# Expert products stored from GpSimd's queue, and the expert stage begun eight steps later

## The edit

The stores of expert products leave SyncE's program and are issued by GpSimd, in a loop of their own ahead of the gathers. The pairs take steps 88 to 183, where they took 80 to 175. A head's maxima are turned one step later, and its products three steps later.

```diff
--- before.py
+++ after.py
@@ -70,7 +70,7 @@
 LAG = 28
 BLOCKS = HEADS * QT * 2
 STEPS = BLOCKS + LAG
-PAIRS_FROM, PAIR_STEPS = 80, 96
+PAIRS_FROM, PAIR_STEPS = 88, 96
 PAIRS_TO = PAIRS_FROM + PAIR_STEPS
 XBUFS, WBUFS, CORNERS = 8, 5, 4
 SHARED_AT = 6
@@ -96,13 +96,13 @@
 def numbered_units():
 
     units = {}
-    for step in range(STEPS + 2):
+    for step in range(STEPS + 6):
         if step < BLOCKS:
             for b in range(BATCH):
                 units["scores", step, b] = len(units)
-        if step % 16 == 1 and 0 < step // 16 <= HEADS:
+        if step % 16 == 2 and 0 < step // 16 <= HEADS:
             units["maxima", step // 16 - 1] = len(units)
-        if (step - LAG) % 16 == 1 and step - LAG > 16:
+        if (step - LAG) % 16 == 4 and step - LAG > 16:
             units["products", (step - LAG) // 16 - 1] = len(units)
     return units
 
@@ -483,11 +483,6 @@
                     sp.wait_ge(mxT_psum, p - XBUFS + 1)
                 sp.dma_start(m_x[:, p % XBUFS, :, :], d_xs[p * PW:(p + 1) * PW].rearrange("(p i) d -> p i d", i=2)).then_inc(mx_in[p % XBUFS], 16)
 
-            def store_products(p):
-
-                sp.wait_ge(my_ready, p + 1)
-                sp.dma_start(d_ys[p * PW:(p + 1) * PW].rearrange("(a p) d -> p a d", a=2), m_y[:, p % 4, :, :]).then_inc(my_out[p % 4], 16)
-
             def maxima_rows(n):
 
                 sp.wait_ge(nmT_ready, n + 1)
@@ -522,7 +517,6 @@
                         load_rows(p + XBUFS + 2)
                     if p + WBUFS < PAIRS:
                         load_weights(p + WBUFS)
-                    store_products(p)
             for k in range(4):
                 sp.wait_ge(y_used, 4 * k + 4)
                 sp.wait_ge(fin_ready, k + 1)
@@ -600,6 +594,9 @@
                     pool.wait_ge(y_used, t - YBUFS + 1)
                 pool.indirect_dma_start(ybuf[t % YBUFS][k], None, d_ys, bass.IndirectOffsetOnAxis(ap=slots[:, t, k:k + 1], axis=0)).then_inc(y_in[t % YBUFS], 16)
 
+            for p in range(PAIRS):
+                pool.wait_ge(my_ready, p + 1)
+                pool.dma_start(d_ys[p * PW:(p + 1) * PW].rearrange("(a p) d -> p a d", a=2), m_y[:, p % 4, :, :]).then_inc(my_out[p % 4], 16)
             for k in range(4):
                 pool.wait_ge(my_out[k], 16 * (PAIRS // 4))
             pool.wait_ge(w8_ready, 1)
@@ -1136,9 +1133,9 @@
                         sent += 1
                 if step < BLOCKS:
                     query_scores(step)
-                if step % 16 == 1 and 0 < step // 16 <= HEADS:
+                if step % 16 == 2 and 0 < step // 16 <= HEADS:
                     maxima_turned(step // 16 - 1)
-                if block % 16 == 1 and block > 16:
+                if block % 16 == 4 and block > 16:
                     products_turned(block // 16 - 1)
                 if 2 <= step < 2 + TILES // TB:
                     values(step - 2)
```

## What the kernel has to compute

```python
xn = _layernorm(x)
# attention: 16 heads of width 8
energy = jnp.einsum('bhqd,bhkd->bhqk', q, k) + bias[None]
att = jax.nn.softmax(energy / (scaling * temp), axis=-1)
out = jnp.einsum('bhqk,bhkd->bhqd', att, v) ... @ Wp + bp
# experts: rw (tokens x 64) holds the weights of the 8 chosen ones
expert_out = jax.vmap(lambda g, u, d: (silu(x @ g.T) * (x @ u.T)) @ d.T)(Wg, Wu, Wd)
routed = jnp.einsum('eth,te->th', expert_out, rw)
x = x + attention + routed + shared
```

## Where the time went without the edit

| | |
|---|---|
| median of 3 runs | 1219.13 us |
| the profiled execution | 1216.46 us, span 1214.7 us |
| mean granted TensorE clock | 0.913 |
| busy share of the span: PE, DVE, ACT, POOL | 78%, 78%, 58%, 27% |
| first and last store of expert products issued | 671.0 and 1003.1 us |
| first and last gather of products | 1006.3 and 1185.5 us |

### Profiler output for the unedited kernel

The page is one execution under the profiler, slowest core; times in us unless marked ns, Lnnn a source line. Parts: engine busy times, 40 slices in busy tenths (PEclk is TensorE's granted clock), DMA queues, the critical chain, the costliest instruction groups (busy, mean ns, idle before and its releaser), DMA issues.

```text
span 1214.7 us, 18963 instructions
## 1 busy us (share of the span) xinstructions
PE 952.9 (78%) x5806; PEld 583.9 (48%) x5806; DVE 948.1 (78%) x1993; ACT 704.9 (58%) x1316; POOL 329.5 (27%) x313
## 2 busy tenths in 40 slices
PE   0833499999998959487774998989897997777785
PEld 0522388888887754242222655655564562222212
DVE  7399999999999668668884996757575767898963
ACT  0597688888888015114663665656564665554573
POOL 0239300000004110677774000000000006775560
PEclk9967699999999979688997998989899999988988
DMA  8700012222211012893333566666666653332221
GB/s 293 276 23 11 18 49 59 63 61 62 57 53 29 12 27 87 184 187 95 74 65 87 148 165 165 167 167 166 164 169 175 166 153 67 66 67 47 51 51 42
DMA packets 125742, 123.49 MB, mean 102 GB/s; under 512 B 17427, under 2 KB 106475, under 8 KB 125611
## 3 DMA queue, kind: packets, MB, share of 16 engines
q1 hardware_dynamic: 103797, 94.74, 27.1%
q10 hardware_dynamic: 12630, 8.65, 6.4%
q0 software_dynamic: 9216, 18.89, 5.7%
HBM read 79.49 MB, written 43.13 MB: 101 GB/s over the span
## 4 chain that ended last, share of the span: by engine, by line
PE 34%; DVE 30%; POOL 10%; issue 9%; ACT 7%; SPq 5%; DMA 4%; ACTq 0%; DVEq 0%; POOLq 0%
DVE arena L1275 11%; POOL d_xs L590 10%; PE psum L867 6%; PE psum L1036 5%; ACT arena L656 5%; PE psum L1104 5%; DVE arena L1278 5%; DVE nmh L1447 5%; DMA arena<-in_w 4%; PE psum L1115 3%; PE psum L1017 2%; PE psum L992 2%; DVE resid L1512 2%; SPq L471 2%; PE psum L1093 2%
## 5 line engine op out<-in xcount | busy, mean ns | idle before, releaser
L1447 DVE TENSOR_REDUCE nmh<-psum 128x1 f32<-128x512 f32 x512 | 332.5, 686 | 103.9 <-PE psum L992 88.8
L656 ACT ACTIVATE arena<-arena,ABC 128x256 f32<-128x256 f32 x608 | 254.5, 497 | 47.7 <-PE psum L867 23.8
L867 PE MATMUL psum<-arena 128*128 128x256 f32 x1024 | 230.3, 384 | 15.9 <-DVE arena L1278 9.2
L601 POOL DMA_INDIRECT arena<-d_ys,slots x128 | 122.5, 957 | 406.6 <-DVE small L1555 349.0
L867 PEld LDWEIGHTS psum<-arena 128*128 128x128 f32 x1024 | 194.7, 192 | 44.8 <-DVE arena L1278 13.6
L1275 DVE SCALAR_TENSOR_TENSOR arena<-arena,decay 128x512 f32<-128x512 f32 x302 | 212.1, 742 | 2.6 <-ACT arena L656 2.2
L992 PE MATMUL psum<-arena 51*128 51x512 bf16 x512 | 104.5, 401 | 74.1 <-DVE nmh L1447 60.1
L590 POOL DMA_INDIRECT d_xs<-xsT,slots x128 | 124.9, 975 | 78.3 <-issue 78.3
L1278 DVE TENSOR_SCALAR arena<-arena 128x512 f32<-128x512 f32 x304 | 114.7, 418 | 0.0
L731 ACT ACTIVATE silu_g<-psum,small 128x1024 f32<-128x1024 f32 x64 | 71.3, 1115 | 65.5 <-PE psum L1017 51.3
L1017 PE MATMUL psum<-arena 51*128 51x512 bf16 x512 | 104.4, 407 | 5.3 <-ACT up L731 2.9
(11 more groups left out here) (245 smaller groups left out, 1411.4 us busy)
## 6 DMA issues: line engine op xcount, KB each, us to landing
arena<-in_w SPq DMA_DIRECT2D x192, 152.0 KB, 2.3
d_xs<-zeros SPq DMA_DIRECT2D x50, 256.0 KB, 2.1
arena<-d_xs SPq DMA_DIRECT2D x96, 128.0 KB, 2.7
d_ys<-xsT SPq DMA_DIRECT2D x96, 128.0 KB, 2.4
corner_p<-d_runs ACTq DMA_DIRECT2D x27, 192.0 KB, 6.2
w_gu<-in_w_gu SPq DMA_DIRECT2D x13, 256.0 KB, 2.7
up<-in_w_gu SPq DMA_DIRECT2D x12, 256.0 KB, 2.7
d_parts<-arena SPq DMA_DIRECT2D x6, 512.0 KB, 2.7
```

The source lines that it names most:

```text
L601: pool.indirect_dma_start(ybuf[t % YBUFS][k], None, d_ys, bass.IndirectOffsetOnAxis(ap=slots[:, t, k:k + 1], axis=0)).then_inc(y_in[t % YB ...
L656: last = sc.activation(of_state(w, c), both_ways(w, h), ACT.Copy, scale=ABC[:, 1, c:c + 1])
L867: last = pe.matmul(bank[5 + v % 2][:, 2 * h * P:2 * (h + 1) * P], diagC[:, c, :], of_state(w, c), start=(c == 0), stop=(c == CH - 1))
L1447: dve.tensor_reduce(nmh[:, n % 2, b * QT + q, a:a + 1], bank[(2, 3, 5)[u % 3]].rearrange("p (a n) -> p a n", a=1), X, ALU.max, negate=True ...
```

## Forecast, written ahead of the run

The prediction took SyncE's queue, issuing without a gap, to pace the pair stage. Store 20, later start 13 and later turns 3, less 3 for sums, gave 33 us: from 1219 to 1186 us, range 1168 to 1207.

## Measured

The edit saved 3.7% of the run time.

The changed kernel takes 1172.2 us (median of 4 runs, 1166.5 to 1173.2) against 1217.0 us for the kernel before (median of 4, 1210.6 to 1219.7). The ratio is 0.963, 95% interval 0.958 to 0.968: 45 us less, inside the forecast range of 1168 to 1207 us and 14 us under the 1186 us named.

The account below looks back on a forecast made before the run.

Parts of the forecast that it names:

- The main cause: Pair stage: SyncE's queue sets the pace at 3.32 us a pair; without the store about 2.85, so TensorE leads near 3.26.
- the store's 20 us: Pair stage: moving the store to GpSimd's queue saves 20 of TensorE's 23.9 us of waits for late weights.
- The later start: Before the pairs: eight more steps mostly fill TensorE's 11.1 us wait; eight fewer follow, 15.6 us less, 13 net.
- 3 us for sums: Behind the last step: nine more weighted sums are left, costing some 3 us.
- The later turns: Turning maxima and products later takes waits for VectorE's copies off TensorE, saving 3 us.
- The feared other side: Pair stage: slow GpSimd stores hold product buffers, 0.5 us a pair, 48 us, 1234 us; over 0.5% slower given 0.05.

## Afterwards

### Why the prediction was right, and where it was short

**The main cause, forecast and shown.** The pair stage, in which one pair of expert tiles is computed a step, was paced by the time that SyncE's queue needed to issue a pair's DMAs, about 3.32 us; that is more than the 3.18 us in which TensorE can do a pair (302 us over 95 pairs). Moving the store out takes its 0.43 us of issue away, and the queue then issues for a pair in 2.68 us where it is quick (2.85 were forecast). So the loads run ahead, and TensorE sets the pace at 302 us for the stage instead of 332. The forecast had the queue issuing without a gap; it waited 16.4 us between 670 and 1000 us, so it was nearly, not wholly, without slack.

Three kernels show it. With the store moved alone the kernel took 1182.3 against 1215.0 us and the stage 302.0 us; with a 4 KB DMA put into SyncE's queue beside the whole change the stage took 341.6 us and the kernel 1208.8 us; with the store back on SyncE, but the reading of the expert's number taken off it (which loads the wrong experts' weights, as many bytes), the stage took 301.1 us and the kernel 1165.2 us. The Trainium skill ("DMA: Bandwidth & Descriptors", section "Issuing engines are not separate DMA queues") says that issuing from several engines only saves sequencer time, as all run on the same 16 DMA engines. The runs agree: moving the stores brought the stage no more (302.0 us) than lightening SyncE's queue did (301.1 us).

**The term that was mis-sized: the store's 20 us.** The prediction took a pair's saving from the waits for late weights alone, 23.9 us, of which it counted 20. The store moved alone gave 29 us (22 to 36 by the interval), and the stage got 30 us shorter. The waits for late weights all went (23.9 us at TensorE's weight loads, 20.8 us at its matmuls), and TensorE's idle time in the stage fell by 21.6 us, close to the 20 counted. The other 8.4 us, which the prediction did not count, are busy time: 301.9 us at a mean granted clock of 0.95 before, 293.5 us at 1.00 after, for the same work. By the timeline they belong in the main to the long waits. Behind the four of 3.6 to 5.0 us eight matmuls took 2.01 us, behind most short ones (0.3 to 1.3 us) 1.11 us. The rows of the waits had the times of the idle engine, not of the slow stretch behind the long ones.

**The later start: 13 us, less 3 us for sums.** The forecast was that the pairs, begun eight steps later, would begin at about the same time, with eight steps fewer behind them. It held: TensorE's 11.1 us wait for the first token rows was filled with eight steps, and eight steps fewer follow the pairs. Begun at step 88 alone, the kernel was 16 us faster (9 to 23 by the interval, which holds the 10 forecast), and the pair stage began at 671.1 us against 671.0, where about 2 us later was forecast. In the changed kernel's own trace it began 6.0 us later (677.0 us); why is open. In the stage behind the pairs, 154.3 us with only the store moved and 139.0 us with only the start moved differ by 15.3 us; 15.6 were forecast for eight steps. The 22.5 us between the two main traces are more, and the kernel before ran that stage at a clock of 0.89 in its profiled execution: with only the store moved, where the program of this stage differs in nothing, it ran at 0.94 and took 154.3 instead of 161.6 us, and with only the turns moved at 0.98 and 153.9 us. So about 7 of the 22.5 us are that one execution's. The nine more weighted sums behind the last step were forecast at 3 us, and the tail went from 50.1 to 53.1 us (with ten more sums in it, 52 against 42).

**The later turns: 3 us.** This was the saving forecast for turning a head's maxima one step later and its products three. It was not seen. Alone the later turns gave a ratio of 0.999 (0.995 to 1.004), which neither shows nor excludes 3 us. The forecast said that waits for VectorE's copies would go. The trace shows that the wait for the products' copy moved: before, the turn waited 8.3 us, and with the turns alone changed the turn and the next head's products with the values waited 7.1 us on the same copy, since both need the same 0.68 us copy of the one accumulator bank. That step of the prediction was wrong in kind, not only in size.

**The sum.** By ratio the three parts alone give 29 + 16 + 1 = 46 us, and together 45 us. Within intervals of some 5 to 7 us either way, no part's gain was taken back by another. The forecast of 33 us fell short by 12: 9 for the store and its clock and 6 for the start (within its interval), less 2 for the turns, which is 13 by the ratios of the parts. That the 3 us for the turns, which nothing shows, covered a little of the shortfall is luck.

**The feared other side** (stores from GpSimd that hold up the four product buffers) did not come. GpSimd issues one in 0.71 us and had waited 199.5 us in 260 for ScalarE's copies; ScalarE never waited for a store, where before it had waited for one twice, 4.7 us in all.

### What to carry to other kernels

Add up what one issuing queue needs for a turn of the loop, with index reads and stores, and compare it with what the busiest engine needs. Where the queue's sum is the larger (here 3.32 against 3.18 us) and the engine waits for loads now and then, 0.4 us taken off the queue counts, wherever it is taken: moving the store or taking out the index read did the same here. And price a long wait of TensorE with the slow stretch that follows it, not with its idle time alone: here 21.6 us of idle time brought 8.4 us of busy time with it.

### What was not expected of the hardware

- A DMA of 4 KB between two places in DRAM cost SyncE's queue 0.51 us, more than the 128 KB store's 0.43 us, and the next load was issued in 0.58 us where it took 0.43 (medians of 96: 0.50, 0.43, 0.58 and 0.43 us). The price of a DMA in the queue doesn't go by its bytes.
- Moved to GpSimd, the same 12.6 MB of stores went in 4,608 packets (the software queue went from 9,216 to 13,824), where SyncE's queue lost 26,112. This had no part in the time: with the stores in SyncE's queue the fast pace was the same.
- The late weights of the kernel before came at regular times. Eight of the nine times that TensorE's matmuls had waited for weights, they went on 7 to 10 us after a 192 KB load from ScalarE's queue was issued, one load about every 28 us. The changed kernel has the same loads and no such wait. Whether that load is what made the weights late, in a queue with no slack to make up for it, was not tried.
- Landing times grew with the pace (weights 2.3 to 3.1 us, stores 2.4 to 3.2 us in the median) and cost nothing, as the loads were issued early enough.
- The pair stage began at 677.0 us in the changed kernel's profiled execution, but at 671.9 us in the kernel with constant expert numbers, which has the same later start and turns. The granted clock between 560 and 580 us was 0.50 in the former and 0.70 in the latter (0.83 in the kernel before), but the changed kernel with the 4 KB DMA had 0.74 there and began at 676.8 us, so this clock alone doesn't account for it. It was not tried.
